# Weighing moved behind the position items and contents in each half of a tile-step on TensorE

### What is the reference?

```python
r = _sin_rpe(Lq, D, w.dtype)
q = (w @ Wq.T).reshape(B, Lq, H, d_head).transpose(0, 2, 1, 3)
...
AC = jnp.einsum('bhid,bhjd->bhij', q + u_bias[None, :, None, :], k)
BD = jnp.einsum('bhid,hjd->bhij', q + v_bias[None, :, None, :], rp)
BD = _rel_shift(BD)
attn = jax.nn.softmax((AC + BD) * scale, axis=-1)
out = jnp.einsum('bhij,bhjd->bhid', attn, v)
...
x = x + 0.5 * _L0_ffn_ref(_layernorm(x, axis=-1), L0_ffn_Wg, L0_ffn_A, L0_ffn_B)
x = x + _L0_attn_ref(_layernorm(x, axis=-1), L0_attn_Wq, L0_attn_Wk, L0_attn_Wv, L0_attn_Wr, L0_attn_u_bias, L0_attn_v_bias)
x = x + 0.5 * _L0_ffn_ref(_layernorm(x, axis=-1), L0_ffn_Wg, L0_ffn_A, L0_ffn_B)
```

### What does the change do?

In PE's body, the two weighings of a half are issued behind its position items and its contents, where they stood between the turns and the position items. Operands, banks, waits and counts of instructions stay as they are.

```diff
                         if there(step, k):
                             turn(step, k, 2 * h)
                             turn(step, k, 2 * h + 1)
-                        weighs = k - 1 + h
-                        if there(step, weighs):
-                            weigh(step, weighs, 2 - 2 * h)
-                            weigh(step, weighs, 3 - 2 * h)
                         if there(step, n):
                             for m in made_at(k, h):
                                 positions(step, n // FT, m)
                         if there(step, k + AC_AHEAD + h):
                             content(step, k + AC_AHEAD + h, 1 - h)
+                        weighs = k - 1 + h
+                        if there(step, weighs):
+                            weigh(step, weighs, 2 - 2 * h)
+                            weigh(step, weighs, 3 - 2 * h)
                         if h and k % FT == 1 and group_there(step, fold_no(k)):
                             fold(step, k)
```

### Where does the old version spend its time?

How to read it: one execution, slowest core, us unless ns; L and a number is a source line. 1 busy time by engine, 2 the same in 40 slices (tenths; PEclk the granted TensorE clock), 3 DMA queues, 4 the chain that set the end, 5 groups by cost and what they waited for, 6 DMA issues and landing times.

```text
span 2991.8 us, 101339 instructions
## 1 busy us (share of the span) xinstructions
PE 2862.4 (96%) x40768; PEld 2022.3 (68%) x40768; DVE 2601.1 (87%) x5002; ACT 2512.9 (84%) x3878; POOL 2317.9 (77%) x4151
## 2 busy tenths in 40 slices
PE   6885999999999999999999999999999999999986
PEld 3651777776777777777777777777777777777756
DVE  5871999899998999999998999999999999999977
ACT  4555998898998998898898988988988988889962
POOL 4557888888788888888788888888888888888850
PEclk8995999999999999999999999999999999999998
DMA  6578788888888888888888888888888888888771
GB/s 228 174 211 217 210 226 230 223 226 233 223 228 230 222 232 226 223 229 229 220 234 224 226 235 221 229 229 226 227 231 224 227 231 229 227 227 222 210 202 57
DMA packets 290228, 656.76 MB, mean 220 GB/s; under 512 B 189536, under 2 KB 256992, under 8 KB 272352
## 3 DMA queue, kind: packets, MB, share of 16 engines
q0 software_dynamic: 190960, 526.89, 66.7%
q1 hardware_dynamic: 98800, 123.38, 13.9%
HBM read 77.19 MB, written 46.14 MB: 41 GB/s over the span
## 4 chain that ended last, share of the span: by engine, by line
PE 86%; POOL 4%; DVE 3%; ACT 3%; DMA 3%; issue 2%; DVEq 0%; SPq 0%; ACTq 0%; POOLq 0%
PE pt_bank L1094 29%; PE acc_bank L1108 19%; PE ac_bank L1080 17%; PE pos_bank L1028 14%; POOL score L896 3%; PE pos_bank L1066 3%; DMA score<-score 2%; PE bank_one L477 1%; ACT score L1155 1%; PE bank_one L262 1%; PE bank_two L262 0%; DVE rest L619 0%; PE bank_one L448 0%; PE bank_two L251 0%; DVE normed_one L152 0%
## 5 line engine op out<-in xcount | busy, mean ns | idle before, releaser
L896 POOL DMA_DIRECT2D score<-score x3999 | 2178.3, 548 | 464.9 <-ACT score L1157 396.3
L1155 ACT COPY score<-pos_bank 128x512 f32<-128x512 f32 x2048 | 1104.1, 597 | 241.3 <-PE pos_bank L1028 239.6
L1165 ACT ACTIVATE score<-score,low 128x1024 f32<-128x1024 f32 x1024 | 1197.9, 1170 | 32.9 <-DVE low L1225 32.9
L1234 DVE COPY prob_t<-pt_bank 128x512 f32<-128x512 f32 x1768 | 1146.8, 683 | 3.6 <-PE pt_bank L1094 3.6
L1094 PEld LDWEIGHTS pt_bank<-ident_sb,score 128*128 128x128 f32 x8192 | 946.6, 142 | 211.7 <-issue 118.1
L1094 PE MATMUL pt_bank<-ident_sb,score 128*128 128x128 f32 x8192 | 1078.1, 274 | 4.3 <-ACT prob_t L1173 1.2
L1225 DVE CUSTOM_DVE_ANT_0 score<-ac_bank,score 128x1024 f32<-128x1024 f32 x512 | 627.0, 1225 | 243.2 <-PE ac_bank L1080 120.5
L1225 DVE CUSTOM_DVE_ANT_0 score<-ac_bank,score,low 128x1024 f32<-128x1024 f32 x512 | 657.2, 1284 | 47.2 <-PE ac_bank L1080 37.6
L1108 PE MATMUL acc_bank<-prob_t,vs 128*32 128x128 f32 x16384 | 659.6, 279 | 0.0
L1028 PE MATMUL pos_bank<-pos,qv 96*32 96x512 bf16 (+15 forms) x12160 | 655.3, 316 | 3.8 <-ACT score L1155 2.5
L1080 PE MATMUL ac_bank<-ks,qu 96*128 96x512 bf16 x2048 | 622.3, 386 | 36.6 <-DVE low L1225 35.9
(11 more groups left out here) (97 smaller groups left out, 847.7 us busy)
## 6 DMA issues: line engine op xcount, KB each, us to landing
score<-score POOLq DMA_DIRECT2D x3937, 129.5 KB, 5.1
pos<-pos_parts SPq DMA_DIRECT2D x96, 128.0 KB, 8.6
qv<-qv_parts SPq DMA_DIRECT2D x192, 64.0 KB, 7.3
ks<-k_parts SPq DMA_DIRECT2D x192, 64.0 KB, 7.3
qu<-qu_parts SPq DMA_DIRECT2D x192, 64.0 KB, 7.3
v_heads<-v_sb SPq DMA_DIRECT2D x8, 1024.0 KB, 6.1
vs<-v_heads SPq DMA_DIRECT2D x32, 256.0 KB, 8.1
pos_parts<-part SPq DMA_DIRECT2D x16, 384.0 KB, 2.7
```

Of the source, the lines that this page charges most:

```text
L896: pool.dma_start(shifted(odd, s, groups, 0), shifted(odd, s, groups, QUAD - 1 - s))\
L1155: act.copy(score[:, at + f, c * BANK:(c + 1) * BANK], ring(m)[:, :]).then_inc(pos_out, 1)
L1165: act.activation(cols, cols, ACT.Exp, bias=low[:, slot(k), NH - 1:NH], scale=-1.0)\
L1234: dve.tensor_copy(prob_t[:, c, :], PT[c % 2][:, :]).then_inc(copied, 1)
```

### What were the times without the change?

| | before |
|---|---|
| median of 3 runs | 2994.92 us |
| profiled execution | 2993.58 us, span 2991.8 us |
| PE matmuls busy | 2862.4 us (96%) |
| PE weight loads busy | 2022.3 us (68%) |
| VectorE (DVE) busy | 2601.1 us (87%) |
| ScalarE (ACT) busy | 2512.9 us (84%) |
| granted TensorE clock, mean | 0.977 |

### What was expected?

The prediction took TensorE as the bound: two more width changes per half, 205 us, cut to about 185 us, with nothing added for ScalarE, gave 3180 us, range 3070 to 3250.

### Did it help?

Slower: a run takes 9.4% more time than it did.

The changed kernel takes 3276.45 us (median of 4 runs, 3275.48 to 3279.77) against 2994.85 us before: a ratio of 1.0939, 95% interval 1.0925 to 1.0954. The direction was forecast; the size, 281.6 us, was not, and the time lies above the range.

What follows compares the result with a forecast made beforehand.

Steps and rivals of the forecast that it cites:

- The bound: From 1000 to 2000 us TensorE sets the pace, busy 998 us; contents that come earlier release nothing it waits for.
- The rival of the prediction: The 0.11 us ahead of contents hides a wait for VectorE; earlier contents remove it: about 2885 us (faster: 0.09).
- The count of boundaries: Changes between full width and strips in each half: four in the new order, where there were two.
- Their price: Each added width change in a half costs about 0.1 us; two of them in 1024 halves, 205 us.
- The discount: Long content matmuls may hide part of a new boundary's cost, so about 185 us rather than 205.
- The term that was set to zero: ScalarE's copy of the sums, about 1 us later once in four tiles; spare tenth absorbs most, nothing added.

### Why the direction was right and the size wrong

In a half of a tile-step TensorE does four jobs: transposes and contents use the array's full 128 columns, weighing and positions strips of 32. Their order was transposes, weighing, positions, contents; the change made it transposes, positions, contents, weighing.

The main cause of the slowdown is the number of changes between full-width jobs and jobs on 32-column strips in a half, four where there were two: the half took 2.68 us where it took 2.42. A kernel that keeps the weighing early and only swaps positions and contents also has four; it took 3241.4 us, and its half took the same 2.68 us. Putting only the positions in front of the weighing leaves two changes and took 2990.92 us, although it doubles the changes between f32 and bf16 and between 128 and 96 rows. Lateness of the weighing is therefore not what costs most, nor is type or rows.

What failed is the size of the sum: the prediction added 185 us, all for two more boundaries, where 281.6 us were measured. Three of its terms were off.

- The bound was read rightly. TensorE set the pace (busy for 997.5 us from 1000 to 2000 us before the change), and earlier contents released nothing: the 0.11 us in front of them stayed when they came ahead of the weighing (0.55 us from positions to contents, before and after). The rival of the prediction, that these 0.11 us were a hidden wait for VectorE, is thereby refuted; they vanished only when the contents stood right behind the transposes, of their own width.
- The count of boundaries, two more per half, was right. Their price was the first term that missed: the prediction took about 0.1 us each and 205 us in all. The half grew by 0.26 us, so 0.13 us each, and 1024 times 0.26 us is 266 us. The prediction had set the 0.1 us of the weighing's boundary by estimate, out of 0.17 us of idle time; beside a job of its own width the weighing is 0.13 us shorter. The Trainium skill, "TensorEngine Tiling (Array Packing)", section Key Properties, says that changing the tiling mode, not just the tile, drains the TensorE. This case's trace agrees: each change of column width costs 0.11 to 0.14 us, and weighing and positions follow each other without such a gap although one uses 128 rows and the other 96, transposes and contents likewise.
- The discount was wrong. The prediction cut its 205 us to 185 because the long content matmuls might hide part of a boundary. They hide none: contents hold the array 0.54 us before a weighing and 0.44 us before transposes, and the changed kernel shares all four job lengths with the kernel that only swaps positions and contents, where a different job stands behind the contents.
- The term that was set to zero was the other miss. The prediction said that ScalarE's spare tenth would absorb most of its later wait for the weighing, whose sums it copies out, and added nothing. ScalarE waits 1.9 us once in four tiles, in program order in front of its copies of the position scores, and TensorE's next position items wait for these, about 0.30 us. With the copy of the sums issued behind the two position copies, the changed kernel took 3240.38 us, 36 us less.
- The terms add up to 266 and 36 us, 302 us, against 281.6 us measured. About 20 us came back, most of it in waits that the kernel before still paid. From 500 to 2800 us, 46 of its 895 halves took over 0.05 us longer than is usual at their place in the four tiles, 14 us in all; of the changed kernel's 805 none did. VectorE's waits for the shifted rows, 24.7 us from 1000 to 2000 us before, are gone from the changed kernel's waits there. That these waits are what made those halves long is likely, and was not tried.

### What carries over to other kernels?

Before reordering jobs on TensorE, write down the column width of each job and count the changes of width around the loop; keep jobs of the same width side by side, and price a change from the profile's chain as the length of a job behind the other width minus its length behind its own. A trace that calls TensorE busy all the time does not show these gaps. Their sign here is a first weight load that starts together with the job's first matmul; idle time before the load is no sign by itself, as 0.17 us stand before the transposes' loads also where no width changes. When a result comes later, look at what stands behind its reader in that engine's program order: a spare tenth of busy time does not absorb a wait in front of work that the bounding engine needs soon.

### What did the runs show of the hardware that was not expected?

- The price of a width change is nearly the same both ways: weighing or positions behind a full-width job are 0.12 to 0.13 us longer than behind strips, contents behind strips 0.11 us longer than behind transposes, and transposes behind strips 0.14 us longer than behind contents. It does not depend on which of the two jobs of the other width stands in front: the orders that were run show all eight such pairs, and each job has one length behind either. All this was at the full granted clock (1.00, 2.4 GHz).
- Full-width weight loads for transposes run ahead under contents: they began at 1501.19 us with the contents streaming until 1501.35. Behind the weighing their first load began together with the first matmul, both at 1504.02 us, and after 0.20 us of idle time. This holds for every job: by the medians of all six kernels' traces from 500 to 2800 us, the first load behind a job of the other width leads the first matmul by at most 0.004 us, and behind a job of its own width by 0.11 to 0.21 us.
- Contents alone in front of the weighing, again with two width changes, took 3078.98 us, 2.7% more than before. About 50 of these 84 us are a dearer pair of boundaries (2.47 us per half, not 2.42), and the rest, as its trace reads, is contents that wait for VectorE's minimum once in four tiles; no further run tested this.
